# Seven PSUM banks of attention as one pool in place of three and four in fixed turn

**Profiler page.** How to read it: one execution, slowest core, us unless ns; L and a number is a source line. 1 busy time by engine, 2 the same in 40 slices (tenths; PEclk the granted TensorE clock), 3 DMA queues, 4 the chain that set the end, 5 groups by cost and what they waited for, 6 DMA issues and landing times. The chain is left out here.

```text
span 2219.8 us, 50108 instructions
## 1 busy us (share of the span) xinstructions
PE 2132.8 (96%) x18836; PEld 1325.0 (60%) x18836; DVE 1919.5 (86%) x3755; ACT 1511.5 (68%) x2930; POOL 214.7 (10%) x287
## 2 busy tenths in 40 slices
PE   2999996999999999999999999999999989999998
PEld 2898984545444445444444444444444468888998
DVE  6888886899999999999999999988888436677887
ACT  3533330477887888888888888888888855555443
POOL 3111111010021300000000000000000000001544
PEclk9999996899999999999999999999999999999999
DMA  6232327112101111010002120011000035542322
GB/s 159 86 142 87 139 91 149 39 36 70 30 19 47 53 47 47 25 47 12 13 16 67 36 74 23 2 23 33 6 19 8 5 115 178 155 150 68 113 76 85
DMA packets 138306, 143.78 MB, mean 65 GB/s; under 512 B 36168, under 2 KB 101320, under 8 KB 137976
## 3 DMA queue, kind: packets, MB, share of 16 engines
q1 hardware_dynamic: 132624, 129.68, 20.6%
q0 software_dynamic: 3072, 8.39, 1.1%
q10 hardware_dynamic: 2432, 3.28, 0.5%
HBM read 88.17 MB, written 51.02 MB: 63 GB/s over the span
## 5 line engine op out<-in xcount | busy, mean ns | idle before, releaser
L1316 DVE TENSOR_REDUCE attn_MX<-psB 128x1 f32<-128x512 f32 (+3 forms) x2176 | 1291.3, 665 | 89.5 <-PE psB L1134 74.5
L1289 ACT ACTIVATE attn_PB<-psB 128x512 f32<-128x512 f32 (+3 forms) x2304 | 1133.3, 563 | 224.6 <-PE psB L1183 140.1
L1183 PE MATMUL psB<-attn_QS,KS 52*128 52x512 f32 (+3 forms) x1152 | 381.0, 435 | 2.0 <-ACT attn_PB L1289 1.0
L1134 PE MATMUL psB<-KS,attn_QS 52*128 52x512 f32 (+3 forms) x1152 | 363.7, 441 | 19.9 <-DMA KS<-picking_rows 17.6
L1183 PE MATMUL psB<-attn_QS,attn_KS 52*128 52x512 f32 (+3 forms) x1152 | 358.5, 445 | 0.9 <-ACT attn_PB L1289 0.5
L1134 PE MATMUL psB<-attn_KS,attn_QS 52*128 52x512 f32 (+3 forms) x1152 | 327.5, 413 | 0.0
L1204 PE MATMUL psB<-attn_PB,attn_V 128*32 128x256 f32 (+5 forms) x3888 | 317.1, 408 | 0.2
L1204 PE MATMUL psB<-attn_PB,V 128*32 128x256 f32 (+5 forms) x3856 | 316.7, 410 | 0.6 <-ACT attn_PB L1289 0.2
L1183 PEld LDWEIGHTS psB<-attn_QS,KS 52*128 52x128 f32 x1152 | 176.4, 184 | 218.0 <-ACT attn_PB L1289 193.5
L1183 PEld LDWEIGHTS psB<-attn_QS,attn_KS 52*128 52x128 f32 x1152 | 166.1, 184 | 217.8 <-ACT attn_PB L1289 195.3
L1134 PEld LDWEIGHTS psB<-KS,attn_QS 52*128 52x128 f32 x1152 | 179.0, 191 | 56.6 <-DVE attn_MX L1316 33.3
(11 more groups left out here) (241 smaller groups left out, 3138.9 us busy)
## 6 DMA issues: line engine op xcount, KB each, us to landing
W<-in_w SPq DMA_DIRECT2D x18, 1024.0 KB, 5.5
qk_parts<-proj_PT SPq DMA_DIRECT2D x32, 512.0 KB, 2.8
attn_QS<-qk_parts SPq DMA_DIRECT2D x192, 64.0 KB
v_rows<-proj_VA SPq DMA_DIRECT2D x32, 256.0 KB, 2.0
attn_KS<-qk_parts SPq DMA_DIRECT2D x96, 64.0 KB, 2.7
KS<-qk_parts SPq DMA_DIRECT2D x90, 64.0 KB, 3.0
XN<-in_x SPq DMA_DIRECT2D x8, 512.0 KB, 9.6
rows_by_place<-proj_ZR SPq DMA_DIRECT2D x32, 128.0 KB, 2.4
```

Of the source, the lines that this page charges most:

```text
L1134: mm = nc.tensor.matmul(ps[:, bank, at * width:(at + 1) * width], QS[rows, i % 4, b, j * P:(j + 1) * P], KS[w][rows, b, kc * CH:kc * CH + ...
L1183: mm = nc.tensor.matmul(ps[:, s % SB, r * P:CH], KS[w][rows, b, kb * P:(kb + 1) * P], QS[rows, i % 4, b, r * P:CH], start=True, stop=(kb < ...
L1289: nc.scalar.activation(PB[:, u % RING, h, r * P:CH], ps[:, s % SB, r * P:CH], ACT.Exp, scale=HD ** -0.5).then_inc(expd, 1)
L1316: nc.vector.tensor_reduce(MX[:, m % 4, first:first + 2 * n - 1:2, kc], ps[:, MB + off % MBANKS, 0:n * w].rearrange("p (h n) -> p h n", h=n ...
```

**Starting point.**

- median of 3 runs: 2216.81 us (2216.16 to 2216.96)
- span of the profiled execution: 2219.8 us
- TensorE matmuls, whole program: 2132.8 us (96%)
- VectorE: 1919.5 us (86%)
- ScalarE: 1511.5 us (68%)
- maximum reductions on VectorE (line 1316): 1291.3 us in 2,176
- exponentials on ScalarE (line 1289): 1133.3 us in 2,304

**Task.**

```
scores = jnp.einsum('bhqd,bhkd->bhqk', q, k) / math.sqrt(hd)
scores = jnp.where(causal[None, None], -jnp.inf, scores)
attn = jax.nn.softmax(scores, axis=-1)
attn_out = jnp.einsum('bhqk,bhkd->bhqd', attn, v)
...
x = x + s * g     # s: attention and dense network, g: silu(experts' network)
```

**Modification.** Banks 0 to 6 form one pool for scores, maximum jobs and the small transposes of the maxima; the value sums move to bank 7. The planner keeps a sorted list of the banks with the time at which its model expects each to be free, takes the first for the next product, and returns it after the modelled reader. It hands back the list of banks with the plan, and the program is built with them. Each product waits for the reader of its own bank's last use, on the semaphore of ScalarE (`expd`) or VectorE (`reduced`). The search keeps eight states in a cell in place of five. The diff, cut to its core:

```diff
-RING = 3
-LAG, SPREAD, KEPT_STATES = 4, 4, 5
+RING, POOL_BANKS = 3, 7
+LAG, SPREAD, KEPT_STATES = 4, 4, 8
...
+    def claim(x):
+
+        (free, bank), *others = x[FREE]
+        x[FREE] = others
+        banks.append(bank)
+        return free, bank
+
+    def release(x, time, bank):
+        x[FREE] = sorted(x[FREE] + [(time, bank)])
+
+    def reduce(x, made, columns, bank):
         x[DVE_AT] = max(x[DVE_AT], made + PE_TO) + REDUCE + columns * REDUCE_COLUMN
-        x[FREE:EXPD] = x[FREE + 1:EXPD] + [x[DVE_AT] + FROM_DVE]
-
-    def activate(x, made, columns, ready=0):
+        release(x, x[DVE_AT] + FROM_DVE, bank)
+
+    def activate(x, made, columns, bank=None, ready=0):
         x[ACT_AT] = max(x[ACT_AT], made + PE_TO, ready) + ACTIVATE + columns * ACTIVATE_COLUMN
+        if bank is not None:
+            release(x, x[ACT_AT] + FROM_ACT, bank)
         return x[ACT_AT] + FROM_ACT
...
+        free, bank = claim(x)
         if j is None:
-            reduce(x, stream(x, "whole", None, CH * COLUMN, NARROW_WEIGHTS, x[FREE]), CH)
+            reduce(x, stream(x, "whole", None, CH * COLUMN, NARROW_WEIGHTS, free), CH, bank)
         elif kc < steps[m][1]:
...
+            both, width = ((free, bank), claim(x)), P * (j + 1)
...
+                reduce(x, made[t], width * len(hs), both[t][1])
...
-        made = stream(x, "rows", h % 2, (CH - r * P) * COLUMN, WEIGHTS, max(x[EXPD], x[ROWS] if k + h == 0 else 0))
+        free, bank = claim(x)
+        made = stream(x, "rows", h % 2, (CH - r * P) * COLUMN, WEIGHTS, max(free, x[ROWS] if k + h == 0 else 0))
...
+        x[EXPD:SUMMED] = x[EXPD + 1:SUMMED] + [activate(x, made, CH - r * P, bank, x[SUMMED + 1 - behind] if behind < 2 else 0)]
...
+    x[FREE] = [(0.0, bank) for bank in range(POOL_BANKS)]
...
             for before in range(4):
-                x = job(x) if before and x else x
+                if before and x:
+                    x, more = logged(lambda: job(x))
+                    used = used + more
...
-    state, plan = min(front, key=end), []
+    state, plan, used = min(front, key=end), [], []
     while state[1]:
         plan.append(state[2])
+        used.append(state[3])
         state = state[1]
-    return plan[::-1]
+    return plan[::-1], lead_banks + [bank for some in used[::-1] for bank in some]
...
+    score_bank, job_bank, x_banks = {}, {}, []
+    next_bank, next_start = iter(banks), iter(starts)
+
+    def place_jobs(count):
+
+        for first, m, (j, hs, kc) in itertools.islice(next_start, count):
+            for off in range(first, first + (2 if j is not None and kc == steps[m][1] else 1)):
+                job_bank[off] = next(next_bank)
+
+    place_jobs(sum(first < j_base[1] + LEAD for first, _, _ in starts))
+    score_bank[0] = next(next_bank)
+    for n, (before, _) in enumerate(plan):
+        (i, k), h = next((i, n // HG - u_base[i]) for i in range(LS) if n // HG < u_base[i + 1]), n % HG
+        score_bank[s_of(i, k, h)] = next(next_bank)
+        if h == HG - 1 and k == rows_at(i) and i + 1 < LS:
+            score_bank[s_rows(i)] = next(next_bank)
+        if (i, k, h) == (LS - 1, 1, HG - 1):
+            x_banks += [next(next_bank), next(next_bank)]
+        place_jobs(before)
...
-        SB, PV, MB, MBANKS = 3, 3, 4, 4
+        PV = POOL_BANKS
...
+                freed = {}
+
                 def max_job(i, off, job):
 
                     j, hs, kc = job
+                    bank = job_bank[off]
+                    if bank in freed:
+                        pe.wait_ge(*freed[bank])
+                    freed[bank] = reduced, off + 1
                     if j is None:
-                        pe.wait_ge(reduced, off - MBANKS + 1)
-                        return count(pe, ps[:, MB + off % MBANKS, :], kc)
+                        return count(pe, ps[:, bank, :], kc)
...
-                    if off >= MBANKS:
-                        pe.wait_ge(reduced, off - MBANKS + 1)
-                    bank = MB + off % MBANKS
...
-                def max_rows(i, s, used, need):
+                def max_rows(i, s, need):
 
                     pe.wait_ge(mparts, need)
-                    if used is not None:
-                        pe.wait_ge(expd, used)
+                    bank = score_bank[s]
+                    if bank in freed:
+                        pe.wait_ge(*freed[bank])
+                    freed[bank] = expd, s + 1
...
                     s, t, b = s_of(i, k, h), h % 2, h // 2
-                    if s >= SB:
-                        pe.wait_ge(expd, s - SB + 1)
+                    bank = score_bank[s]
+                    if bank in freed:
+                        pe.wait_ge(*freed[bank])
+                    freed[bank] = expd, s + 1
...
                     pe.wait_ge(early, 64)
-                    pe.wait_ge(reduced, j_base[LS])
                     for b in range(2):
+                        pe.wait_ge(*freed[x_banks[b]])
                         for j in range(TPC):
-                            mm = nc.tensor.transpose(ps[:, MB + b, j * P:(j + 1) * P], XI[:, j, b * P:(b + 1) * P], keep["ident"][:, :])
+                            mm = nc.tensor.transpose(ps[:, x_banks[b], j * P:(j + 1) * P], XI[:, j, b * P:(b + 1) * P], keep["ident"][:, :])
...
```

More of the change, by code:

```diff
@@ L786, in plan_products @@
         low[n] = min(max(low[n], low[n + 1] - 2), high[n])
-    MODE, BEGUN, ENDED, ISSUED, ACT_AT, DVE_AT, OPS, HALVES, FREE, EXPD, SUMMED, PARTS, ROWS, SUMS = 0, 1, 3, 5, 6, 7, 8, 9, 10, 14, 17, 19, 20, 21
+    MODE, BEGUN, ENDED, ISSUED, ACT_AT, DVE_AT, OPS, HALVES, FREE, EXPD, SUMMED, PARTS, ROWS, SUMS = 0, 1, 3, 5, 6, 7, 8, 9, 10, 11, 14, 16, 17, 18
+    banks = []
     def stream(x, mode, g, time, load, ready):
@@ L802, in stream @@
         return begin + time
-    def reduce(x, made, columns):
+    def claim(x):
[6 more added lines that the diff above has]
+    def reduce(x, made, columns, bank):
         x[DVE_AT] = max(x[DVE_AT], made + PE_TO) + REDUCE + columns * REDUCE_COLUMN
-        x[FREE:EXPD] = x[FREE + 1:EXPD] + [x[DVE_AT] + FROM_DVE]
-    def activate(x, made, columns, ready=0):
+        release(x, x[DVE_AT] + FROM_DVE, bank)
+    def activate(x, made, columns, bank=None, ready=0):
         x[ACT_AT] = max(x[ACT_AT], made + PE_TO, ready) + ACTIVATE + columns * ACTIVATE_COLUMN
+        if bank is not None:
+            release(x, x[ACT_AT] + FROM_ACT, bank)
         return x[ACT_AT] + FROM_ACT
@@ L817, in job @@
         x[OPS] += 1
+        free, bank = claim(x)
         if j is None:
-            reduce(x, stream(x, "whole", None, CH * COLUMN, NARROW_WEIGHTS, x[FREE]), CH)
+            reduce(x, stream(x, "whole", None, CH * COLUMN, NARROW_WEIGHTS, free), CH, bank)
         elif kc < steps[m][1]:
-            reduce(x, stream(x, "rows", hs[0] % 2, CH * COLUMN, WEIGHTS, x[FREE]), CH)
+            reduce(x, stream(x, "rows", hs[0] % 2, CH * COLUMN, WEIGHTS, free), CH, bank)
         else:
-            free, width = x[FREE:FREE + 2], P * (j + 1)
+            both, width = ((free, bank), claim(x)), P * (j + 1)
             for t in range(2):
                 for _ in hs:
-                    stream(x, "rows", t, width * COLUMN, WEIGHTS, free[t])
+                    stream(x, "rows", t, width * COLUMN, WEIGHTS, both[t][0])
             for _ in range(2):
@@ L829, in job @@
             for t in range(2):
-                reduce(x, made[t], width * len(hs))
+                reduce(x, made[t], width * len(hs), both[t][1])
         if x[OPS] == len(starts) or starts[x[OPS]][1] > m:
@@ L836, in rows @@
     def rows(x):
+        free, bank = claim(x)
         for _ in range(TPC):
-            made = stream(x, "columns", None, P * COLUMN, MASK_WEIGHTS, max(x[EXPD], x[PARTS]))
-        x[EXPD:SUMMED] = x[EXPD + 1:SUMMED] + [activate(x, made, CH)]
-        x[ROWS] = x[SUMMED - 1] + ROWS_MOVE
+            made = stream(x, "columns", None, P * COLUMN, MASK_WEIGHTS, max(free, x[PARTS]))
+        x[ROWS] = activate(x, made, CH, bank) + ROWS_MOVE
     def score(x, n):
@@ L850, in score @@
         behind = x[HALVES] // 2 - 1 - (n // HG - RING)
-        x[EXPD:SUMMED] = x[EXPD + 1:SUMMED] + [activate(x, made, CH - r * P, x[SUMMED + 1 - behind] if behind < 2 else 0)]
+        x[EXPD:SUMMED] = x[EXPD + 1:SUMMED] + [activate(x, made, CH - r * P, bank, x[SUMMED + 1 - behind] if behind < 2 else 0)]
         if h == HG - 1 and k == rows_at(i) and i + 1 < LS:
             rows(x)
+        if (i, k, h) == (LS - 1, 1, HG - 1):
+            for _ in range(2):
+                claim(x)
         return x
@@ L878, in plan_products, with logged, keep @@
     rows(x)
-    front = [(x, None, None)]
+    front, lead_banks = [(x, None, None, None)], banks[:]
+    def logged(made):
+        first = len(banks)
+        y = made()
+        return y, banks[first:]
     for n in range(len(tiles)):
         cells = {}
-        def keep(x, back, counts):
+        banks.clear()
+        def keep(x, back, counts, used):
```

(44 more changed lines are left out.)

**Effect.** Run time went down by 1.5%.

| | before | after |
|---|---|---|
| median | 2216.48 us (4 runs) | 2179.76 us (4 runs, 2178.59 to 2189.45) |
| ratio | | 0.9845, 95% interval 0.9825 to 0.9864 |

A forecast was written before the change was run, and what follows sets the result against it. TensorE was taken to bound attention, its product work unchanged; 29 to 68 fewer rounds at about 0.33 us each were to save 10 to 22 us, giving 2,204 us, range 2,186 to 2,221.

The forecast's parts named there:

- TensorE sets the pace, not VectorE or ScalarE: In attention, 500 to 1760 us, TensorE is busy 1,255 of 1,260 us; VectorE has 80 us idle, ScalarE 197 us.
- the roof of any gain: VectorE's idle 80 us in attention, from 500 to 1760 us, was claimed to cap whatever the change could gain.
- The gain comes from 3 to 7% fewer turns between row products and value products: In TensorE's attention order, longer stretches were to give 29 to 68 fewer rounds, about 0.33 us each: 10 to 22 us.
- three banks let TensorE run at most three scores ahead: TensorE against ScalarE in attention: a common pool allows four or five scores ahead, so the planner can lengthen stretches.
- The price of 0.118 us per product: TensorE's row stretches: six products take 0.90 us and two 0.43 us, giving 0.118 us per product and 0.20 us per stretch.
- Eight kept states help a little: In the planner's search, eight kept states instead of five were to help the plan a little; no size given.
- The way to the other side: Frozen bank order drifts from chip: 0.3 us lost on one in fifty of 4,500 products, about 2,234 us; slower 0.18.

**Why the prediction gave the right side and less than half the gain.**

The main cause of the measured 36.7 us: with one pool of seven banks, TensorE no longer waits for one reader's next bank in turn while another bank is free, and the order of its work can be planned on that. With the order of before kept product for product and only the banks pooled, the kernel was 12.4 us faster. The other 24.3 us came with the new order, which needs the pool: the same new order with banks in fixed turn made the kernel 102.3 us slower than before.

- *TensorE sets the pace, not VectorE or ScalarE.* Right in the main: the order of TensorE's products and the banks they wait for moved the time both ways, with the readers' work unchanged. But its busy time of 1,255 of 1,260 us, on which this step rested, hid waits for its readers. VectorE's idle time of 80 us was named as the roof of any gain, and 36.7 us is under it. Little of that roof is left: from 500 to 1500 us VectorE is now busy for 986.4 us, before 965.2.
- *The gain comes from 3 to 7% fewer turns between row products and value products, 0.33 us each, 10 to 22 us.* This is the step that failed, by being taken for the whole. The count was right: 849 stretches of row products became 805, 5.2% fewer. (The forecast reckoned with some 970, from 7,744 records of value products at eight to a stretch; in fact 119 of the 849 value stretches hold sixteen.) At the forecast's 0.33 us that is 14.5 us, and the forecast of 2,204 us stood on such a sum. Two terms were left out. The first is time lost inside stretches to banks in turn: the forecast saw that three banks let TensorE run at most three scores ahead, used this only to argue for longer stretches, and put the waits themselves at nothing. With the order kept, the same 849 stretches shrank from 812.3 to 796.7 us; in one of them three pairs of products started 0.49 us apart, each score waiting for an exponential, and the whole took 1.41 us in place of 0.90. The second is pairing. The price of 0.118 us per product was drawn through stretches of two and six and taken for odd numbers too. But a stretch of five takes as long as one of six (0.899 and 0.900 us), since the two halves of the rows stream side by side. The new order has 132 odd stretches in place of 210; 78 at 0.118 us are 9.2 us. The 44 stretches fewer, at 0.195 us each, are 8.6 us. Value stretches gave 3.9 us (576.3 to 572.4), though the same new order in fixed turn took 576.4 us there. What the row stretches take beyond an undisturbed length, estimated at 0.195 us + 0.236 us for each pair of products begun, fell by 13.3 us (86.8 to 73.5): together 35.0 us in the traces. Of that excess 71.1 us were left when only the banks were pooled, so the shorter waits came with the pool, and the new order added fewer turns and fewer odd stretches. The Trainium skill, TensorEngine Tiling (Array Packing), Key Properties, says that a change of tiling mode drains TensorE and that tiles work independently; the 0.195 us per stretch, and in the stretch named above the pairs whose two products start together, fit it.
- *Eight kept states help a little.* Right: 4.7 us alone in fixed turn, 6.7 us beside the pool (2186.42 against 2179.76 us, with runs of one kernel up to 14.6 us apart).
- *The way to the other side: banks frozen from a model, where the chip drifts from it, cost about 27 us against a gain of 10.* It did not happen on that scale. With the order kept and only the banks pooled, 24 stretches grew by over 0.06 us, 6.0 us together, while 103 shrank, 19.9 us together. The planner's model of times had that kernel 11.6 us ahead and the chip gave 12.4; for the change itself it had 37.5 us and the chip gave 36.7.
- *The range, 2,186 to 2,221 us.* It was built on turns alone and so ended 6 us above the measured 2179.76 us. With the pool but without the wider search the kernel took 2186.42 us.

Another explanation fell as well: a fourth bank for scores in fixed turn (and three for maximum jobs), with the order planned for it, was 43.0 us slower, and its fastest run 31.1 us; a part of the 43.0 us is a lower granted clock (0.964 to 0.978 in its runs). How the 24.3 us divide among fewer turns, rarer odd stretches and shorter waits was not measured by a run of its own; only the trace sums in the second step speak to it, and a few us between two traces are not settled. The trace of the change also had a stretch of lower clock (0.76 from 415 to 440 us, where before had 1.00), which makes the 13.3 us too low; the trace of the kernel before spans 2219.8 us, some 5 us more than its timed runs, which may make it too high.

**What to carry to other kernels.**

Where two readers drain one writer's buffers, a split in fixed turn makes the writer wait for one reader while the other's buffers lie empty; a pool with each product sent to the bank that a model expects to be free first gave 12.4 us of 2216 here with nothing else changed. Plan the order again with the pool: that gave twice as much again, and the same order without the pool lost 102.3 us. An order planned on a time model should be replayed in that model under each variant before any forecast, since here it came within 1 us of the chip's median in four of six cases, and had the right sign in the two that it missed by 9.7 and 24.7 us. Once the writer wastes less, look at the readers again: here VectorE went from 965.2 to 986.4 busy us in 1,000.

**What the runs showed that was not expected.**

Odd numbers of products in a stretch are paid as the next even number: in the kernel before 0.670 us for three and 0.664 for four, 0.899 for five and 0.900 for six.

The granted clock fell to half in the middle of steady work. In the kernel with four and three banks it was 0.50 from 717 to 751 us, that is 1.2 GHz of 2.4 GHz, after 252 us at 1.00 in which TensorE was busy for 250.72 us. In those 34 us it has 257 matmul records, where the kernel before, at 1.00, has 342. What brings the clock down there is open. Runs of one kernel differ with it: the change took 2189.45 us at a mean clock of 0.976 and 2178.59 us at 0.981.
